# A graph block's input normalisation: statistics on ScalarE in two passes, and a new table of slots

## What was changed

The statistics "p" leave VectorE. ScalarE makes them in two passes over `X`, with its accumulator (`accum_out`): a Copy of each of the four tiles that sums the row (`sum_p`), one small instruction for minus the mean (`nmean_p`), then, one slot later (`sq_p`), a Square of x - mean for each tile that sums again, Ln and Exp on that sum, and `nm_p`. Both passes write their elementwise output into the tile of `H0` that the Relu overwrites afterwards. The gather of the next `X` on GpSimd gets a wait on `ssq_p` of the chunk before. `tanh` stands ahead of `rd` in ScalarE's code now; where silu and tanh would fall in one slot they would share their table loads. And the whole table has other numbers.

```diff
-        AT_DVE = dict(st_p=-15, pick0=-6, pick1=-2, yv0=9, yv1=16, rden=11, elu=15, st_l=15, st_a=17, gm=24, st_f=30, hh=24)
-        AT_ACT = dict(ln_p=-15, ap_p=-15, h0T0=-13, h0T1=-13, xcp0=-12, xcp1=-12, z0=-11, z1=-11, silu=-9, rd=-8, sp0=-7, sq0=-7, sp1=-3, sq1=-3, exp=14, ln_l=16, ap_l=16, hLT0=18, hLT1=18, ln_a=18, ap_a=18, hAT0=20, hAT1=20, tanh=23, f0=25, f1=25, f2=26, f3=26, ln_f=30, ap_f=30)
-        AT_POOL = dict(gx=-19, dt0=-5, dt1=-1, ga=9, loc=11, diff=21, xb=22, fg=31, fo=33, out=34, dtx0=-5, dtx1=-1)
+        AT_DVE = dict(st_p=-20, pick0=-6, pick1=-4, yv0=10, yv1=16, rden=3, elu=16, st_l=16, st_a=17, gm=25, st_f=29,
+                      hh=25)
+        AT_ACT = dict(ln_p=-17, ap_p=-16, h0T0=-14, h0T1=-14, xcp0=-12, xcp1=-12, z0=-11, z1=-11, silu=-9, rd=-8,
+                      sp0=-7, sq0=-7, sp1=-5, sq1=-4, exp=15, ln_l=16, ap_l=17, hLT0=18, hLT1=18, ln_a=17, ap_a=17,
+                      hAT0=19, hAT1=19, tanh=24, f0=25, f1=26, f2=26, f3=27, ln_f=29, ap_f=30, sq_p=-16)
+        AT_POOL = dict(gx=-24, dt0=-6, dt1=1, ga=-4, loc=6, diff=24, xb=22, fg=31, fo=31, out=35, dtx0=-6, dtx1=1)
...
-        USES = dict(h0T0=(-13, 1), h0T1=(-13, 2), in0=(-12, 0), in1=(-12, 1), in2=(-11, 1), in3=(-11, 2), cv0=(-10,
-                    1), cv1=(-9, 2), dbc=(-8, 2), dt0=(-7, 0), dt1=(-3, 1), hg0=(14, 1), hg1=(14, 2), hLT0=(18, 2),
-                    hLT1=(18, 0), out0=(16, 0), out1=(17, 1), hAT0=(20, 2), hAT1=(20, 0), gate0=(21, 0), gate1=(23,
+        USES = dict(h0T0=(-14, 1), h0T1=(-14, 0), in0=(-13, 1), in1=(-12, 0), in2=(-11, 2), in3=(-11, 1), cv0=(-11,
+                    0), cv1=(-11, 1), dbc=(-8, 1), dt0=(-7, 2), dt1=(-6, 0), hg0=(13, 0), hg1=(14, 2), hLT0=(18, 2),
+                    hLT1=(18, 1), out0=(16, 1), out1=(16, 2), hAT0=(18, 0), hAT1=(18, 2), gate0=(21, 2), gate1=(21,
...
@@ GpSimd, step gx
+                    a_act.wait(pool, cc - 1, "ssq_p")
...
@@ ScalarE
-                    norm(cc, "p")
+                    act.wait_ge(s_x, (cc + 1) * (16 * SUB))
+                    a_pe.wait(act, cc - 3, "out1")
+                    for t in range(SUB):
+                        last = nc.scalar.activation(H0[:, mm % 3, t, :], X[:, mm % 3, t, :], ACT.Copy,
+                                                    accum_out=sum_p[:, t:t + 1])
+                    a_act.done(last, "sum_p")
+                    a_act.wait(act, cc, "sum_p")
+                    a_act.done(nc.scalar.activation(nmean_p[:, :], sum_p[:, :], ACT.Copy, scale=-1.0 / D), "mean_p")
+                at = AT_ACT["sq_p"]
+                if due(at, s, on):
+                    cc, mm = c - at // NG, m - at // NG
+                    a_act.wait(act, cc, "mean_p")
+                    for t in range(SUB):
+                        last = nc.scalar.activation(H0[:, mm % 3, t, :], X[:, mm % 3, t, :], ACT.Square,
+                                                    bias=nmean_p[:, t:t + 1], accum_out=sum_p[:, t:t + 1])
+                    a_act.done(last, "ssq_p")
...
@@ VectorE
-                at = AT_DVE["st_p"]
-                if due(at, s, on):
-                    cc, mm = c - at // NG, m - at // NG
-                    dve.wait_ge(s_x, (cc + 1) * (16 * SUB))
-                    stats(cc, "p", lambda t: X[:, mm % 3, t, :])
```

More of the change, by code:

```diff
@@ L875, in build @@
         HLT = sb("HLT", [P, HALVES, CH])
+        sum_p = sb("sum_p", [P, SUB])
+        nmean_p = sb("nmean_p", [P, SUB])
         rden = sb("rden", [P, SUB, NH])
@@ new lines, in build @@
+        AT_ACT = dict(ln_p=-17, ap_p=-16, h0T0=-14, h0T1=-14, xcp0=-12, xcp1=-12, z0=-11, z1=-11, silu=-9, rd=-8,
+                      sp0=-7, sq0=-7, sp1=-5, sq1=-4, exp=15, ln_l=16, ap_l=17, hLT0=18, hLT1=18, ln_a=17, ap_a=17,
+                      hAT0=19, hAT1=19, tanh=24, f0=25, f1=26, f2=26, f3=27, ln_f=29, ap_f=30, sq_p=-16)
+        AT_POOL = dict(gx=-24, dt0=-6, dt1=1, ga=-4, loc=6, diff=24, xb=22, fg=31, fo=31, out=35, dtx0=-6, dtx1=1)
+        AT_SP = dict(rd=-6, bc=-3, st0=-3, st1=4)
@@ new lines, in build @@
+        AT_PE = dict(y0=4, y1=9, y2=13, y3=16, D0=2, D1=12)
+        USES = dict(h0T0=(-14, 1), h0T1=(-14, 0), in0=(-13, 1), in1=(-12, 0), in2=(-11, 2), in3=(-11, 1), cv0=(-11,
+                    0), cv1=(-11, 1), dbc=(-8, 1), dt0=(-7, 2), dt1=(-6, 0), hg0=(13, 0), hg1=(14, 2), hLT0=(18, 2),
+                    hLT1=(18, 1), out0=(16, 1), out1=(16, 2), hAT0=(18, 0), hAT1=(18, 2), gate0=(21, 2), gate1=(21,
+                    0), ff1_0=(25, 1), ff1_1=(25, 0), ff1_2=(25, 1), ff1_3=(26, 2), ff2_0=(27, 1), ff2_1=(27, 2))
@@ L915, in build @@
             (AT_ACT["ln_f"], "ln_f rs_f rn_f nm_f"), (AT_ACT["ap_f"], "nr0 nr1"),
-            (AT_ACT["ln_p"], "ln_p rs_p rn_p nm_p"), (AT_ACT["ap_p"], "relu"),
+            (AT_ACT["ln_p"], "sum_p mean_p"), (AT_ACT["sq_p"], "ssq_p ln_p rs_p nm_p"), (AT_ACT["ap_p"], "relu"),
             (AT_ACT["ln_l"], "ln_l rs_l rn_l nm_l"), (AT_ACT["ap_l"], "nrL"),
@@ L928, in build @@
             (AT_DVE["yv0"], "yv0"), (AT_DVE["yv1"], "yv1"), (AT_DVE["rden"], "den rden"), (AT_DVE["st_f"], "st_f ag_f"),
-            (AT_DVE["st_p"], "st_p ag_p"), (AT_DVE["st_a"], "st_a ag_a"), (AT_DVE["elu"], "elu0 elu1"),
+            (AT_DVE["st_a"], "st_a ag_a"), (AT_DVE["elu"], "elu0 elu1"),
             (AT_DVE["st_l"], "st_l ag_l"), (AT_DVE["pick0"], "series0 pick0"), (AT_DVE["gm"], "gm0 gm1"),
@@ L1251, in slot @@
                 if due(at, s, on):
-                    cc = c - at // NG
-                    norm(cc, "p")
+                    cc, mm = c - at // NG, m - at // NG
[9 more added lines that the diff above has]
+                if due(at, s, on):
+                    cc, mm = c - at // NG, m - at // NG
+                    a_act.wait(act, cc, "mean_p")
[3 more added lines that the diff above has]
+                    a_act.done(last, "ssq_p")
+                    a_act.wait(act, cc, "ssq_p")
+                    a_act.done(nc.scalar.activation(rs["p"][:, :], sum_p[:, :], ACT.Ln, scale=1.0 / D, bias=eps_c[:, :]),
+                               "ln_p")
+                    a_act.wait(act, cc, "ln_p")
+                    a_act.done(nc.scalar.activation(rs["p"][:, :], rs["p"][:, :], ACT.Exp, scale=-0.5), "rs_p")
+                    a_act.wait(act, cc, "rs_p")
+                    for t in range(SUB):
+                        last = nc.scalar.activation(nm["p"][:, t:t + 1], nmean_p[:, t:t + 1], ACT.Identity,
+                                                    scale=rs["p"][:, t:t + 1])
+                    a_act.done(last, "nm_p")
                 at = AT_ACT["ap_p"]
@@ L1257, in slot @@
                     a_act.wait(act, cc, "nm_p")
-                    a_pe.wait(act, cc - 3, "out1")
                     for t in range(SUB):
@@ L1345, in slot @@
                     a_act.done(nc.scalar.activation(XS[:, mm % 2, 2:4, :], XS[:, mm % 2, 2:4, :], ACT.Silu), "siluz")
+                at = AT_ACT["tanh"]
+                if due(at, s, on):
+                    cc = c - at // NG
+                    if not due(AT_ACT["silu"], s, on):
+                        nc.scalar.preload_act_table_set("silu_and_others")
+                    for h in range(HALVES):
+                        w = home[f"gate{h}"][:, :]
+                        a_pe.wait(act, cc, f"gate{h}")
+                        a_act.done(nc.scalar.activation(w, w, ACT.Tanh, scale=0.5), f"g{h}")
+                if due(AT_ACT["silu"], s, on) or due(AT_ACT["tanh"], s, on):
                     nc.scalar.preload_act_table_set("natural_log_exp_and_others")
@@ L1360, in slot @@
                     softplus_log(c - at // NG, 0)
-                at = AT_ACT["tanh"]
-                if due(at, s, on):
[L1363 to L1369, removed]
                 for k in range(FF // P):
```

3 lines of the change are left out of this document (removed).

## What the kernel has to compute

```
h = jnp.maximum(_layernorm(x, axis=-1), 0.0)        # (x - mean) / sqrt(var + eps)
x = x + _L0_gnn_ref(h, edge_index, ...)
```

## The kernel as it stood

| | us |
|---|---|
| median of 3 runs | 9862.44 (9860.83 to 9872.49) |
| the profiled execution, its own time | 9855.91 |
| its span, first to last instruction | 9854.0 |
| busy: VectorE | 8143.2 (83%) |
| busy: TensorE | 7476.4 (76%) |
| busy: GpSimd | 6881.5 (70%) |
| busy: ScalarE | 6231.1 (63%) |
| granted TensorE clock, mean | 0.843 of full speed |

### One profiled run, no edit

One profiled execution on the slowest core, in us unless ns is written; L12 is line 12 of the kernel. 1 busy time (PEld: TensorE's weight loads), 2 busy tenths in 40 slices (PEclk: granted clock), 3 DMA queues, 4 the chain that ended last, 5 costly groups with the idle time before them and its releaser, 6 DMA issues.

```text
span 9854.0 us, 126409 instructions
## 1 busy us (share of the span) xinstructions
PE 7476.4 (76%) x26004; PEld 3817.5 (39%) x26004; DVE 8143.2 (83%) x13369; ACT 6231.1 (63%) x11880; POOL 6881.5 (70%) x4252
## 2 busy tenths in 40 slices
PE   7732587777777877787778777887788778877876
PEld 5611243433343333343333333333334333433333
DVE  8897688888888888888888888888888888888886
ACT  3500566666666666666666666666666666666665
POOL 5533577777777777777777777777777777777775
PEclk8755788888888888888888888888888888888888
DMA  7222444444454444444444454445444544444443
GB/s 274 60 25 25 116 133 139 140 138 135 135 140 136 137 135 139 138 137 132 140 138 138 130 142 137 137 130 143 136 139 131 141 138 139 131 139 139 139 135 89
DMA packets 674961, 1292.35 MB, mean 131 GB/s; under 512 B 97886, under 2 KB 112243, under 8 KB 674064
## 3 DMA queue, kind: packets, MB, share of 16 engines
q1 hardware_dynamic: 584296, 1086.78, 38.7%
q0 software_dynamic: 79968, 193.14, 7.5%
q10 hardware_dynamic: 9800, 2.99, 0.1%
HBM read 1057.38 MB, written 225.79 MB: 130 GB/s over the span
## 4 chain that ended last, share of the span: by engine, by line
PE 45%; DVE 19%; issue 14%; ACT 10%; DVEq 1%; ACTq 0%; POOL 0%; DMA 0%; SPq 0%; POOLq 0%
DVE HS L1552 8%; PE PSW L1478 7%; PE PSW L1505 7%; PE PSW L1511 7%; PE PSW L1447 5%; DVE GS L1562 3%; PE PSW L1454 3%; PE PSW L1457 3%; ACT PSA L1233 2%; PE PSY L1400 2%; PE PSW L1463 2%; PE PSW L1499 2%; PE PSW L1469 2%; PE PSW L1472 2%; DVE st_f L1536 1%
## 5 line engine op out<-in xcount | busy, mean ns | idle before, releaser
L1089 POOL TENSOR_TENSOR DB<-DXR,BB 128x1024 f32<-128x1024 f32 x1568 | 3681.3, 2363 | 1367.2 <-DMA DXR<-dx_rows 707.9
L1552 DVE TENSOR_TENSOR_SCAN HS<-PSA,last_h,DB 128x512 f32<-128x512 f32 x3136 | 3863.2, 1278 | 366.7 <-ACT PSA L1233 158.5
L1233 ACT ACTIVATE PSA<-DTR,a_rep 128x512 f32<-128x512 f32 x3136 | 2101.4, 691 | 1303.8 <-DVE HS L1552 1294.9
L1562 DVE TENSOR_TENSOR GS<-HS,CC 128x1024 f32<-128x1024 f32 x1568 | 1907.5, 1217 | 0.6
L1447 PE MATMUL PSW<-out_w,YV 128*128 128x256 f32 x1568 | 544.3, 508 | 472.7 <-DVE YV L1570 472.7
L1478 PE MATMUL PSW<-HAT,ff_w 128*128 128x512 f32 x1568 | 867.9, 706 | 15.6 <-ACT F L1376 8.4
L1400 PE MATMUL PSY<-GS,sel_y 128*32 128x512 f32 x6272 | 791.4, 613 | 57.2 <-issue 44.0
L1505 PE MATMUL PSW<-H0T,in_w 128*128 128x512 f32 x1568 | 725.5, 605 | 2.1 <-ACT XCP L1312 1.5
L1493 PE MATMUL PSW<-ff_w,F 128*128 128x256 f32 x3136 | 709.3, 379 | 0.0
L1511 PE MATMUL PSW<-XCP,conv_d 128*128 128x512 f32 x1568 | 689.3, 592 | 0.0
L1463 PE MATMUL PSW<-ident,LV 128*128 128x128 f32 x784 | 168.0, 353 | 654.4 <-ACT RS L1286 654.4
(11 more groups left out here) (220 smaller groups left out, 14225.8 us busy)
## 6 DMA issues: line engine op xcount, KB each, us to landing
DTR<-dt_rows SPq DMA_DIRECT2D x1568, 256.0 KB, 3.4
DXR<-dx_rows SPq DMA_DIRECT2D x1568, 256.0 KB, 3.9
agg_table<-zeros SPq DMA_DIRECT2D x98, 520.0 KB, 8.8
dt_rows<-DT SPq DMA_DIRECT2D x196, 256.0 KB, 2.0
dx_rows<-DTX SPq DMA_DIRECT2D x196, 256.0 KB, 2.3
BB<-bc_rows SPq DMA_DIRECT2D x196, 256.0 KB, 4.6
CC<-bc_rows SPq DMA_DIRECT2D x196, 256.0 KB, 5.5
X<-in_x,idx POOLq DMA_INDIRECT x392, 6.2
```

The costliest lines, as they stand in the source:

```text
L1089: c_pool.done(nc.gpsimd.tensor_tensor(DB[:, db_at(m1, s1), :, :], DXR[:, s1 % LDR, :].unsqueeze(1).broadcast_to([P, QN, CH]), BB[:, m1 % 2 ...
L1233: c_act.done(nc.scalar.activation(PSA[:, q, :], DTR[:, s1 % LDR, :], ACT.Exp, scale=a_rep[:, q, group(s1):group(s1) + 1]), f"a{q}_{s1}")
L1552: c_dve.done(nc.vector.tensor_tensor_scan(HS[:, q, :], PSA[:, q, :], DB[:, db_at(m, s), q, :], last_h[:, group(s), q:q + 1], ALU.mult, ALU ...
L1562: c_dve.done(nc.vector.tensor_tensor(GS[:, gs_at(m, s), :, :], HS[:, :, :], CC[:, m % 2, :, :], ALU.mult), f"g{s}")
```

## Forecast, written ahead of the run

VectorE's stops were taken to bound the kernel: 76.7 us a chunk without them, plus new stops of 1.7 + 1.8's parts 0.8 and 1.1, and 0.2, gives 80.5 against 88.74; over 97 chunks 9063 us, range 8880 to 9380.

## Timing with the edit

The kernel now needs 7.8% less time.

The changed kernel takes 9093.49 us (median of 4 runs, 9086.37 to 9101.8) against 9864.14 for the kernel before; the ratio is 0.9218, 95% interval 0.9202 to 0.9234. The prediction was 9063, with a range of 8880 to 9380. The profiled execution took 9097.63.

The account below looks back on a forecast made before the run.

Parts of the forecast that it names:

- the stop before slot 3: VectorE's scan waiting for `PSA`: ScalarE needs 20.5 us from slot 15's scans, VectorE 18.8; a new stop of 1.7 us.
- the projection: Output projection on TensorE ahead of `st_a`: 6.7 us against 7.1 of VectorE work, cover 0.4 thick; 0.2 us added.
- The list of stops: VectorE's stops in one chunk of the kernel before: 5.13, 1.16 and 1.80, 1.18, and a late `PSA`; together 10.1 us.
- the stop before `pick1`: Slot 12, shared by `sq1` and `pick1`: ScalarE ready 2.45 us after the scans, VectorE after 1.38; a stop of 1.1 us.
- The four that were named: VectorE stops to be removed: 5.13 before `gm`, 2.96 before `elu`, 1.18 before `st_a`, 0.85 for the late `PSA`.
- The price of the accumulation: Four Copy and four Square on ScalarE with accumulator: 4.4 us taken, near the middle of 2.8 and 5.8.
- The stop before slot 9: ScalarE needs 6.3 us from slot 7's scans, VectorE 1.53 + 4.0; a stop of 0.8 us.
- the 1 to 3 us that the prediction named as its sign: Sign in the changed kernel's profile: a VectorE stop for `PSA` before slot 3 of 1 to 3 us.
- GpSimd at nothing: GpSimd's 65.9 us stay, `DB` is made two slots ahead; no cost, with the 14 us that remain of 80 as cover.
- a sign of being wrong: In the changed kernel's profile: VectorE waiting for `DB` would show the prediction wrong.
- The slower case: Rival, chance 0.05: ScalarE's stretch before slot 3's `PSA` becomes the bound; at 2 us an instruction, some 10190 us.
- the free accumulator: Rival, chance 0.15: the eight instructions cost 2.8 us, stop before slot 3 0.1, chunk 78.9, time about 8910.

Follow-up runs that it names:

- The table alone: The changed kernel with the input's statistics back on VectorE, in slot 15 of the new table: 9212.1 us, ratio to the kernel before 0.9342.
- the statistics alone: The kernel before, old table, with the statistics on ScalarE, both passes ahead of the Relu in slot 1: 9979.55 us, ratio 1.0121.
- the gate alone: The kernel before with only `tanh`, `gm` and `hh` one slot later (24, 25, 25): 10197.16 us, ratio 1.0335.
- The run that put 1.6 us in and got 1.66 out: The changed kernel with the four accumulating copies done twice on ScalarE in slot 15: 9224.64 us, ratio to the kernel before 0.9358.

## Review

### Why the prediction was right, and where it was off

*The total* was right by cancelling. The forecast gave 80.5 and the chunk shown took 80.66, but single terms missed by up to 1.2 us: the stop before slot 3 was 1.2 too dear and the projection 0.2. The list of stops had also left out one that the chunk of the kernel before had ahead of slot 6, and that is gone (VectorE in order of time):

```profile
5005.09 2.47 DVE L1552 TENSOR_TENSOR_SCAN HS<-PSA,last_h,DB 128x512 f32<-128x512 f32 x2 [0.58 <-POOL DB L1089]
```

That is 0.4 more saved. Against these 1.8 us, the stop before `pick1` was 0.7 too cheap, the one of 0.33 before the first `series` was not forecast, and some 0.9 us are spread over the slots in small gaps, at most 0.4 in one. That the chunk came within 0.2 us is luck.

*What bounds the kernel.* Right: the stops of VectorE. The four that were named (5.13, 2.96, 1.18, and the late `PSA` before slot 4) are gone, and 80.66 stands where 80.5 was forecast. The table alone gave 652 of the 771 us, the statistics alone lost 115. Which numbers of the table removed the stops of `elu` and `st_a` was argued from the order of the work; no run moved them singly. For `gm` the runs with the gate alone and with `rd` ahead of `tanh` show that the slot numbers don't do it without the order.

*The price of the accumulation* was mis-sized: 3.8 us measured, 4.4 taken. The trace now has the instruction that was missing, a readout of 0.19 us that adds some 0.1 to each. Measured means are 401 ns for the copy and 498 for the square. By the formula of the Trainium skill (ScalarE: Activation LUTs, What ACT_TABLE_LOAD costs) an estimate for them is 399 and 493, so the trace agrees. The readouts are most of the 1 us between 2.8 and 3.8.

*The stop before slot 3*: 0.5 us (0.72 less 0.21), not 1.7, and below the 1 to 3 us that the prediction named as its sign. The size missed, and in part the path. From the end of slot 15's scans (5044.44) to the first `PSA` of slot 3 (63.13 and 0.65) ScalarE needed 19.3 us where I had 20.5; 0.6 of the difference are the accumulations, the rest overlaps of 0.1 to 0.2 at each change of instruction that I had counted full. VectorE needed 19.0 where I had 18.8. The prediction took ScalarE's whole queue from slot 15 on as the cause. The run that put 1.6 us in and got 1.66 out shows that this queue has no slack. But without any accumulation the stop was 0.70, and with the copies gone from the stretch 0.58: a second path, from VectorE's `mv_a` over `ln_a` and `ap_a` to `PSA`, is almost as long and holds it. The prediction did not have this path.

*The stop before slot 9*: 0.8 forecast, 0.83 measured.

*The stop before `pick1`*: 1.1 forecast, 1.82 measured. This is the second step that missed: I started ScalarE's slot 12 at the end of the scans, but the chain ahead of it in slot 11 was late. It waited 0.93 us for `ff1_3` before `f3`, had three softplus instructions behind that, and came to its `PSA` pair only at 5027.41:

```profile
5024.91 0.69 ACT L1407 ACTIVATE F<-PSW,ff_b 128x512 f32<-128x512 f32 x1 [0.93 <-PE PSW L1509]
...
5027.41 1.28 ACT L1239 ACTIVATE PSA<-DTR,a_rep 128x512 f32<-128x512 f32 x2
```

*The projection*: 0.2 added for a cover 0.4 thick; it cost nothing. The stretch of 6.7 us in the earlier trace rows had its first group at 3.78, behind 5.06 us of standing still, at a granted clock of 0.50 over 5067.90 to 5071.70. After the change TensorE stands still for 1.11 and the same group takes 1.99, at 1.00 over 5050.53 to 5052.52. The second group ends at 5055.11, so the cover ahead of `st_a` (5057.42) is 2.3 thick:

```profile
5050.53 1.99 PE L1478 MATMUL PSW<-out_w,YV 128*128 128x256 f32 x8 [1.11 <-DVE YV L1601]
```

*GpSimd at nothing*: right in the regular chunks, and for a wrong reason. The cover isn't the 14 us by which GpSimd is idle in a chunk. Its `DB` of slot 0 waited for a transfer and was ready at 5044.78, 1.2 us ahead of the scan at 5045.98. The prediction named a wait of VectorE for `DB` as a sign of being wrong. It stands at five of the 14 loop ends (2.0 to 2.4 us, above), and the chunk before had one of 0.58:

```profile
5042.41 4.67 POOL L1094 TENSOR_TENSOR DB<-DXR,BB 128x1024 f32<-128x1024 f32 x2 [6.38 <-DMA DXR<-dx_rows]
```

*The loop's end* was not in the prediction. I took the saving of one regular chunk times 97. The regular chunk saves 8.1, but the mean chunk went from 89.07 to 81.17, 7.9. Of the 30 us between 9063 and 9093, about 20 are there: 14 long chunks, 4.5 us above the regular ones instead of 3.1.

*The code's order in slot 8* was missing from the working. I put tanh straight behind the `PSA` pair, as the order of the changed kernel has it, and got the right number without seeing that the few moved lines were worth 271 us; this was luck as well. A reader of the table alone would have got it wrong, as my own expectation for the gate alone shows.

*The rivals.* The slower case needed accumulating instructions of 1.6 us; they take 0.4 and 0.5. The measured 3.8 us lie between the 2.8 of the free accumulator and my 4.4, and nearer to the latter. The stop before slot 3, 0.5, was nearer to the free case (0.1 against 1.7). But a free accumulator would not have brought that case's 1.6 us a chunk, as the stop was 0.70 with no accumulation at all.

### What to carry to other kernels

In a kernel whose engines pass work round in slots, work out the gain from the stops of the engine that closes the loop: remove each, and for each look at what the engine it waited for has queued ahead, in the order of the code and not of the table. Moving work to an engine with idle time gained 1.2 us a chunk with slots made for it and lost 1.2 us in the old ones, from the same instructions. That a stretch has no room for more work doesn't show that it gets shorter with less: look for the second path to the same wait. When one stop is removed the next often stands a few tenths behind it (here `st_f` behind `pick1`), so the gain can be far below the stop: 25 us here, for a stop of 1.82 us in each of 98 chunks.
